# Adjacency and node features stored block by block in DRAM, for a graph layer and 30 scan steps on 8 cores

## The chip, the cores and the metric

The kernel runs on all 8 cores of one Trainium2 chip. Each core takes 2 of the 16 graphs and runs the same program on its own data; the cores exchange nothing. The metric is the device time in microseconds (us) of the slowest core. Engines are named PE (matrix unit), DVE (vector), ACT (scalar with its tables), POOL (gpsimd) and SP (which here only issues transfers); a q behind a name is the engine's sequencer, and PEld is PE's loading of weights.

## The reference, cut to what matters

```
x = x + gnn(layernorm(x), adj, weight, bias)        # x: (16, 512, 128) f32, adj: (16, 512, 512) int32
    masks = (adj == 1..4)                           # R = 4 relations
    h = einsum('rbnm,bmd->rbnd', masks, x)          # sum over neighbours
    y = einsum('rbnd,rdo->bno', h, weight) + bias
x = x + ffn(layernorm(x)):  30 times
    h = h + 0.01 * tanh(h);  h = h * sigmoid(h)
    h = layernorm(h) * ln_w + ln_b
    h = einsum('bsc,dc->bsd', h, W) + b
```

## The kernel before, in words

A core's 2 graphs of 512 nodes are cut into C = 4 chunks (c = 0 to 3) of 256 nodes each; chunks 0 and 1 are graph 0, chunks 2 and 3 graph 1. The nodes that are summed over lie on the 128 partitions, in T = 4 tiles for a graph. A **half** is two of these four tiles. All loads are made by half:

- `load_x(b, half)` (line 216) brings 128 KB of graph b, 128 partitions by 256 floats, so 1 KB for each partition.
- `load_adj(c, half)` (line 220) brings 256 KB of the transposed adjacency, 128 partitions by 512 integers, so 2 KB for each partition.

SP issues all loads in one list: x of graph 0 (2 transfers), adjacency of chunks 0 and 1 (4), x of graph 1 (2), the relation weights `wg` (line 229), the constants (line 230), adjacency of chunks 2 and 3 (4). Each transfer has its own semaphore.

The graph stage, which the loads feed, goes like this. DVE normalises x half by half (`stats_of_x`, `normalise_x` at line 477) and splits it in two half-precision parts (`split_x`, lines 485 and 488). ACT converts each half of the adjacency to bf16 (`convert`, line 397), in chunk order. DVE compares it with 1 to 4 into four masks (`compare`, line 497; `compare_all`, line 504, for chunks 2 and 3). PE multiplies x parts and masks (`sum_masks`, line 314), 4 matmuls for each relation and half. ACT copies the sums out of PSUM (`copy_h`, line 402), PE multiplies them with the relation weights (`times_weights`, line 324). PE also prepares the weights of the scan (`prepare_w2`, lines 293 and 294) once chunk 1's sums are copied out; DVE finishes them (`finish_w`, from line 543), and then comes chunk 0's way into the scan.

Each engine works through a list written out by hand. On DVE it begins: stats (0,0), normalise (0,0), stats (0,1), split (0,0), compare (0,0), normalise (0,1), split (0,1), compare (0,1), compare (1,0), compare (1,1). On ACT: convert 0, convert 1, `copy_h` of chunk 0, convert 2, convert 3, `copy_h` of chunk 1. On PE: 12 warm-up matmuls without data (line 331), the sums of chunk 0 (first halves, then second halves), those of chunk 1, `times_weights` of chunk 0, `prepare_w2`. After that comes the scan, 30 steps over four chunks in a fixed rotation, which loads nothing; at the end each chunk is stored.

Of the kernel before, what the change touches and what calls it, by code (L numbers as in the profile page):

```python
# [12 lines left out]
CORES = 8  # L13
# [42 lines left out]
def build(nc, x, adj_t, gnn_weight, columns, rows, out):  # L56
# [1 line left out]

    P, B, T, D = x.shape
    R = gnn_weight.shape[1]
    N = T * P
    assert D == P and B == 2 and T % 2 == 0
# [3 lines left out]
    CPB = T // TPC  # L68
    C = B * CPB

    HALVES = 2
    HT = T // HALVES
    WARM_UP = 12
    OWN = TPC * P

    with ExitStack() as ctx:
        def sb(name, shape, dt=F32):
            return ctx.enter_context(nc.sbuf_tensor(name, shape, dt))

        def sem(name):  # L80
            return ctx.enter_context(nc.semaphore(name))

        def sems(name, n):
            return [sem(f"{name}_{i}") for i in range(n)]
# [12 lines left out]
        x1 = sb("x1", [P, B, T, D])  # L97
        adj_in = sb("adj_in", [P, C, T, OWN], I32)
# [46 lines left out]

        s_x = [sems(f"s_x{b}", HALVES) for b in range(B)]
        s_adj = [sems(f"s_adj{c}_", HALVES) for c in range(C)]
        s_consts = sem("s_consts")
# [47 lines left out]
        def chunk_of(buf, c):  # L196

            j = c % CPB * TPC
            return buf[:, c // CPB, j:j + TPC]
# [12 lines left out]
        @block.sync  # L212
        def _(sp):
            def load_x(b, half):
                own = slice(half * HT, (half + 1) * HT)
                sp.dma_start(x1[:, b, own], x[:, b, own]).then_inc(s_x[b][half], 16)  # L216

            def load_adj(c, half):
                own = slice(half * HT, (half + 1) * HT)
                sp.dma_start(adj_in[:, c, own], adj_t[:, c, own]).then_inc(s_adj[c][half], 16)  # L220

            for half in range(HALVES):
                load_x(0, half)
            for c in range(CPB):
                for half in range(HALVES):
                    load_adj(c, half)
            for half in range(HALVES):
                load_x(1, half)
            sp.dma_start(wg[:, :, :], gnn_weight).then_inc(s_wg, 16)
            sp.dma_start(consts[:, :], columns).then_inc(s_consts, 16)  # L230
            for c in range(CPB, C):
                for half in range(HALVES):
                    load_adj(c, half)

            for i in range(3):
                sp.wait_ge(s_split, 2 * i + 1)
                if i == 0:
                    sp.wait_ge(s_ones, 3)
                sp.dma_start(bias3[i:i + 1, :], part[i][:, :]).then_inc(s_bias3, 16)
            for c in LAST_ORDER:  # L240
                sp.wait_ge(s_sum[c], 1)
                sp.dma_start(chunk_of(out, c), chunk_of(x1, c)).then_inc(s_out, 16)
            sp.wait_ge(s_out, 16 * C)

        @block.gpsimd
        def _(pool):
# [3 lines left out]
            def graph_rstd1(b):  # L250

                for half in range(HALVES):
                    own = slice(half * HT, (half + 1) * HT)
                    pool.wait_ge(s_var1, b * HALVES + half + 1)
                    nc.gpsimd.tensor_tensor(rstd1[:, b, own], var1[:, b, own], minus_half[:, 0:HT], ALU.pow)\  # L255
                        .then_inc(s_rstd1, 1)
# [31 lines left out]
        def _(pe):  # L288
# [7 lines left out]
            def sum_masks(c, r, halves):  # L296

                b = c // CPB
                for half in halves:
# [11 lines left out]
                    for part_of_x, written in ((x_hi, s_hi), (x_lo, s_lo)):  # L311
                        pe.wait_ge(written, b * HALVES + half + 1)
                        for i in range(half * HT, (half + 1) * HT):
                            last = nc.tensor.matmul(hT_ps[r], part_of_x[:, b, i, :], masks[:, c, r, i, :],  # L314
# [71 lines left out]
        def _(act):  # L386
# [5 lines left out]
            def convert(c):  # L392

                for half in range(HALVES):
                    own = slice(half * HT, (half + 1) * HT)
                    act.wait_ge(s_adj[c][half], 16)
# [276 lines left out]
```

## Time and profile before

| | |
|---|---|
| time, 3 runs | 173.64, 173.85 and 175.55 us, median 173.85 |
| profiled execution | 173.64 us; span of its slowest core (core 4) 171.8 us |
| spans of the 8 cores | 169.2 to 171.8 us |
| busy, slowest core | PE 145.6 us (85%), DVE 154.7 (90%), ACT 132.2 (77%), POOL 104.1 (61%) |
| HBM | 3.08 MB read, 0.52 MB written, 21 GB/s over the span |

The span goes from a core's first to its last instruction; the time is that of the slowest core with what lies around its span, 173.64 - 171.8 = 1.84 us. The page cuts the span into 40 slices of 4.3 us: the DMA engines are busy only in the first four of them and at the end, where the results are stored. In the slices between, DVE stands at 9 tenths or more.

### The profile page before, as it was taken

The numbers are of one execution on the slowest core, as the hardware profiler recorded it, in microseconds if no ns is written. First come the engines' busy times: TensorE is split into PE (matmuls) and PEld (weight loads), VectorE is DVE, ScalarE is ACT, GpSimd is POOL, SyncE is SP. The second block draws the span as 40 slices with busy tenths as digits, with TensorE's granted clock in tenths as the row PEclk, the third lists the DMA queues.
The fourth block names the chain that finished last, engine by engine and source line by source line (L and its number), as shares of the span: only waits on it lengthen the run. The fifth ranks groups of instructions, "written<-read, shape, count | busy, mean of one in ns | idle before, by whom it ended". The sixth has DMA issues, their size and how long they took to land.

```text
span 171.8 us, 3394 instructions; the slowest of 8 cores (169.2 to 171.8 us)
## 1 busy us (share of the span) xinstructions
PE 145.6 (85%) x1048; PEld 116.4 (68%) x1048; DVE 154.7 (90%) x507; ACT 132.2 (77%) x386; POOL 104.1 (61%) x193
## 2 busy tenths in 40 slices
PE   6499989958888888889988888888888888888881
PEld 2178878946777777777777777777677777777750
DVE  2499686779999999999999999999999999999992
ACT  3159133548999999999999999999999999999960
POOL 1203053337777777777777777777777777777761
PEclk9969999999999999999999999999999999999997
DMA  4891000000000000000000000000000000000002
GB/s 86 179 386 71 0 2 0 4 0 2 0 0 4 4 0 0 0 4 0 0 4 0 4 0 0 0 4 0 2 0 0 6 0 0 0 8 0 0 31 92
DMA packets 2708, 3.82 MB, mean 22 GB/s; under 512 B 385, under 2 KB 1538, under 8 KB 2690
## 3 DMA queue, kind: packets, MB, share of 16 engines
q1 hardware_dynamic: 2688, 3.61, 7.1%
q8 instruction: 8, 0.13, 0.3%
q14 instruction: 10, 0.08, 0.1%
q10 hardware_dynamic: 2, 0.00, 0.0%
HBM read 3.08 MB, written 0.52 MB: 21 GB/s over the span
## 4 chain that ended last, share of the span: by engine, by line
DVE 74%; PE 9%; issue 6%; POOL 3%; DMA 3%; ACT 1%; SPq 0%; POOLq 0%; DVEq 0%
DVE psum L616 29%; DVE stats L460 24%; DVE u L603 17%; PE psum L314 6%; DMA adj_in<-adj_t 3%; PE psum L324 2%; POOL rstd L261 2%; DVE var L622 1%; POOL rstd L274 1%; DVE h L528 1%; DVE x L511 1%; ACT tanh_out L413 1%; DVE st L460 1%; SPq L216 0%; DVE x L518 0%
## 5 line engine op out<-in xcount | busy, mean ns | idle before, releaser
L274 POOL TENSOR_TENSOR rstd<-var,minus_half 128x2 f32<-128x2 f32 x120 | 83.8, 698 | 39.8 <-DVE var L622 34.8
L346 PE MATMUL psum<-w,vT 128*128 128x128 f32 x480 | 77.0, 283 | 0.5 <-ACT vT L423 0.5
L346 PEld LDWEIGHTS psum<-w,vT 128*128 128x128 f32 x480 | 62.8, 191 | 5.2 <-ACT vT L423 1.0
L337 PE MATMUL psum<-consts,u 128*128 128x128 f32 x240 | 49.0, 287 | 17.8 <-DVE u L603 17.8
L616 DVE TENSOR_TENSOR psum<-psum,rstd 128x256 f32<-128x256 f32 x120 | 51.6, 430 | 0.9 <-POOL rstd L274 0.8
L460 DVE BATCH_NORM_STATS2 stats<-v 128x6 f32<-128x256 f32 x120 | 51.0, 425 | 1.0 <-ACT v L418 1.0
L418 ACT ACTIVATE v<-u 128x256 f32<-128x256 f32 x120 | 49.5, 413 | 2.6 <-DVE u L603 2.6
L423 ACT ACTIVATE vT<-psum 128x256 f32<-128x256 f32 x120 | 45.9, 382 | 7.1 <-PE psum L337 1.0
L413 ACT ACTIVATE tanh_out<-psum 128x256 f32<-128x256 f32 x116 | 44.2, 381 | 6.2 <-PE psum L355 5.3
L337 PEld LDWEIGHTS psum<-consts,u 128*128 128x128 f32 x240 | 27.0, 141 | 31.0 <-DVE u L603 30.6
L603 DVE SCALAR_TENSOR_TENSOR u<-tanh_out,psum 128x256 f32<-128x256 f32 x116 | 47.3, 408 | 0.1
L355 PE MATMUL psum<-bias,ones 128*128 128x256 bf16 x120 | 33.3, 278 | 1.5 <-DVE psum L616 1.5
L355 PEld LDWEIGHTS psum<-bias,ones 128*128 128x128 bf16 x120 | 11.7, 97 | 6.7 <-DVE psum L616 2.3
L314 PE MATMUL psum<-masks,x_hi 128*128 128x256 f16 x64 | 13.3, 292 | 2.4 <-DVE masks L497 2.4
L270 POOL TENSOR_SCALAR var<-stats 128x2 f32<-128x2 f32 x60 | 13.1, 218 | 2.6 <-DVE stats L460 2.6
L314 PE MATMUL psum<-masks,x_lo 128*128 128x256 f16 x64 | 13.2, 291 | 0.0
L622 DVE TENSOR_SCALAR var<-stats 128x2 f32<-128x2 f32 x60 | 10.2, 170 | 2.1
L402 ACT ACTIVATE hT<-psum 128x256 f32<-128x256 f32 x16 | 5.8, 380 | 6.7 <-PE psum L314 6.5
L261 POOL TENSOR_TENSOR rstd<-var,minus_half 128x2 f32<-128x2 f32 x4 | 4.6, 1160 | 9.9 <-DVE var L465 9.9
L255 POOL TENSOR_TENSOR rstd<-var,minus_half 128x2 f32<-128x2 f32 x4 | 2.7, 696 | 11.2 <-DVE var L465 11.2
L314 PEld LDWEIGHTS psum<-masks,x_hi 128*128 128x128 f16 x64 | 6.5, 105 | 4.2 <-DVE masks L497 2.9
L397 ACT ACTIVATE adjT<-adj_in 128x512 bf16<-128x512 int32 x8 | 4.7, 624 | 5.9 <-DMA adj_in<-adj_t 5.9
(41 smaller groups left out, 61.3 us busy)
## 6 DMA issues: line engine op xcount, KB each, us to landing
adj_in<-adj_t SPq DMA_DIRECT2D x8, 256.0 KB, 7.3
x<-x SPq DMA_DIRECT2D x4, 128.0 KB, 5.6
out<-x SPq DMA_DIRECT2D x4, 128.0 KB, 1.9
wg<-gnn_weight SPq DMA_DIRECT2D x1, 256.0 KB, 7.4
consts<-columns SPq DMA_DIRECT2D x1, 193.0 KB, 7.4
bias<-part SPq DMA_DIRECT2D x3, 0.2 KB, 1.7
ffn_bias<-rows ACTq DMA_DIRECT2D x1, 0.5 KB
```

The source lines that it names most:

```text
L270: nc.gpsimd.tensor_scalar(var[:, c], stats[:, c, :, 2], D * EPS, None, ALU.add).then_inc(s_var[c], 1)
L274: nc.gpsimd.tensor_tensor(rstd[:, c], var[:, c], minus_half[:, 0:TPC], ALU.pow)\
L314: last = nc.tensor.matmul(hT_ps[r], part_of_x[:, b, i, :], masks[:, c, r, i, :], start=(i == 0 and part_of_x is x_hi), stop=(i == T - 1 an ...
L337: last = nc.tensor.transpose(uT_ps[c][:, t, :], u[:, c, t, :], ident)
L346: last = nc.tensor.matmul(h_ps[c][:, t, :], vT[:, c, t, :], w2[:, :], start=(t == 0), stop=(t == TPC - 1))
L355: nc.tensor.matmul(h_ps[c], ones3[:, :], bias3[:, :].unsqueeze(1).broadcast_to([P, TPC, D]), start=False, stop=True, skip_group_check=True ...
L413: nc.scalar.activation(tanh_out[:, c], src, ACT.Tanh).then_inc(s_tanh[c], 1)
L418: nc.scalar.activation(v[:, c], u[:, c], ACT.Silu).then_inc(s_v[c], 1)
L423: nc.scalar.activation(vT[:, c], uT_ps[c], ACT.Silu).then_inc(s_vT[c], 1)
L460: return nc.vector.bn_stats(st.rearrange("p t s -> p (t s)"), src.rearrange("p t d -> p d t"))
L603: nc.vector.scalar_tensor_tensor(out=u[:, c], in0=tanh_out[:, c], scalar=TANH_SHARE, in1=h0[:, c] if step == 0 else h_ps[c], op0=ALU.mult, ...
L616: nc.vector.tensor_tensor(h_ps[c], h_ps[c], over_features(rstd[:, c]), ALU.mult)\
```

## The change

Two arrays are stored in another order in DRAM, by the host, before the launch. The adjacency was (partition, chunk, tile, own node): one transfer picked 2 KB out of every 16 KB, 128 times. It is now (chunk, half, partition, tile, own node): one transfer reads 256 KB that lie in one piece. x was (partition, graph, tile, feature): one transfer picked 1 KB out of every 4 KB, 128 times. It is now (graph, half, partition, tile, feature): 128 KB in one piece. What arrives where on the chip is the same; so are the number, the size, the destination and the order of the transfers, and every other instruction. The weights, the constants and the output are laid out as before. Two constants of `build` are now read off the shape, so that each later line is numbered one less.

```diff
-    P, B, T, D = x.shape
+    B, HALVES, P, HT, D = x.shape
+    T = HALVES * HT
...
-    HALVES = 2
-    HT = T // HALVES
...
             def load_x(b, half):
                 own = slice(half * HT, (half + 1) * HT)
-                sp.dma_start(x1[:, b, own], x[:, b, own]).then_inc(s_x[b][half], 16)
+                sp.dma_start(x1[:, b, own], x[b, half]).then_inc(s_x[b][half], 16)
...
             def load_adj(c, half):
                 own = slice(half * HT, (half + 1) * HT)
-                sp.dma_start(adj_in[:, c, own], adj_t[:, c, own]).then_inc(s_adj[c][half], 16)
+                sp.dma_start(adj_in[:, c, own], adj_t[c, half]).then_inc(s_adj[c][half], 16)
...
-    x_split = np.asarray(x).reshape(CORES, B, T, P, D).transpose(0, 3, 1, 2, 4)
-    adj_split = np.asarray(adj).reshape(CORES, 2 * B, N // 2, T, P).transpose(0, 4, 1, 3, 2)
+    x_split = np.asarray(x).reshape(CORES, B, 2, T // 2, P, D).transpose(0, 1, 2, 4, 3, 5)
+    adj_split = np.asarray(adj).reshape(CORES, 2 * B, N // 2, 2, T // 2, P).transpose(0, 1, 3, 5, 4, 2)
```

## Rows read from the trace of the kernel before

**Rows 1.** Spans of the cores, with the mean granted clock of PE.
```profile
core 0: 169.2 us, clock 0.995
core 1: 169.9 us, clock 0.995
...
core 4: 171.8 us, clock 0.983
...
core 6: 170.7 us, clock 0.991
```

**Rows 2.** Timeline, core 4: start us, us, engine, line, out<-in, count, idle before.
```profile
7.54 0.63 ACT L397 ACTIVATE adjT<-adj_in 128x512 bf16<-128x512 int32 x1 [4.80 <-DMA adj_in<-adj_t]
...
8.55 0.39 PE L314 MATMUL psum<-masks,x_hi 128*128 128x256 f16 x2 [2.42 <-DVE masks L497]
```

**Rows 3.** Timeline, DVE: start of line 543 on cores 0, 1, 4, 6.
```profile
17.37 0.28 DVE L543 TENSOR_TENSOR bias<-psum,ffn_bias 1x128 f32<-1x128 f32 x1 [0.30 <-PE psum L294]
...
18.09 0.28 DVE L543 TENSOR_TENSOR bias<-psum,ffn_bias 1x128 f32<-1x128 f32 x1 [0.59 <-PE psum L294]
...
19.81 0.28 DVE L543 TENSOR_TENSOR bias<-psum,ffn_bias 1x128 f32<-1x128 f32 x1 [1.59 <-PE psum L294]
...
18.76 0.28 DVE L543 TENSOR_TENSOR bias<-psum,ffn_bias 1x128 f32<-1x128 f32 x1 [0.30 <-PE psum L294]
```

**Rows 4.** Windows, core 4: stretch, busy (instructions), granted clock, DMA share, GB/s.
```profile
2.00:3.00 1.00, 1.00 (x3) 0.30 (x2) 0.00 (x0) 0.73 (x2) 0.00 (x0) 1.00 0.78 247
3.00:5.00 2.00, 2.00 (x6) 0.76 (x5) 0.96 (x4) 0.00 (x0) 0.69 (x1) 1.00 0.59 83
5.00:7.00 2.00, 1.13 (x4) 0.25 (x2) 1.37 (x5) 0.00 (x0) 0.70 (x1) 1.00 0.87 120
7.00:9.00 2.00, 0.45 (x4) 0.42 (x5) 0.80 (x4) 0.63 (x1) 0.00 (x0) 0.98 1.00 308
9.00:12.00 3.00, 3.00 (x16) 2.13 (x15) 2.93 (x14) 1.89 (x3) 0.00 (x0) 0.50 1.07 389
```

**Rows 5.** Windows, core 5.
```profile
7.00:9.00 2.00, 1.80 (x16) 1.49 (x16) 1.93 (x9) 0.47 (x1) 0.00 (x0) 1.00 0.92 81
...
12.00:13.00 1.00, 1.00 (x12) 0.90 (x10) 0.96 (x5) 0.42 (x2) 0.00 (x0) 1.00 1.04 390
```

**Rows 6.** The page's counts of DMA packets, and of the load and store queue.
```profile
DMA packets 2708, 3.82 MB, mean 22 GB/s; under 512 B 385, under 2 KB 1538, under 8 KB 2690
...
q1 hardware_dynamic: 2688, 3.61, 7.1%
```

**Rows 7.** Timeline, core 1, first conversion, first sums, second masks and sums.
```profile
5.23 0.63 ACT L397 ACTIVATE adjT<-adj_in 128x512 bf16<-128x512 int32 x1 [2.50 <-DMA adj_in<-adj_t]
...
6.62 0.39 PE L314 MATMUL psum<-masks,x_hi 128*128 128x256 f16 x2 [1.09 <-DVE masks L497]
...
8.38 0.89 DVE L497 TENSOR_SCALAR masks<-adjT 128x512 f16<-128x512 bf16 x4
...
8.73 0.39 PE L314 MATMUL psum<-masks,x_hi 128*128 128x256 f16 x2 [0.19 <-DVE masks L497]
```

**Rows 8.** Timeline, core 0, second masks and sums.
```profile
9.18 2.51 DVE L497 TENSOR_SCALAR masks<-adjT 128x512 f16<-128x512 bf16 x12
...
9.52 0.39 PE L314 MATMUL psum<-masks,x_hi 128*128 128x256 f16 x2 [0.19 <-DVE masks L497]
```

**Rows 9.** Timeline, core 1, conversions and copies ahead of line 293.
```profile
13.34 2.62 ACT L397 ACTIVATE adjT<-adj_in 128x512 bf16<-128x512 int32 x4 [1.22 <-DMA adj_in<-adj_t]
...
15.87 1.19 ACT L402 ACTIVATE hT<-psum 128x256 f32<-128x256 f32 x4
...
17.20 0.46 PE L293 MATMUL psum<-wT_scaled,centre 128*128 128x128 f32 x2 [0.39 <-ACT hT L402]
```

**Rows 10.** Timeline, core 6, first conversion and first sums.
```profile
7.79 0.63 ACT L397 ACTIVATE adjT<-adj_in 128x512 bf16<-128x512 int32 x1 [5.02 <-DMA adj_in<-adj_t]
...
8.80 0.39 PE L314 MATMUL psum<-masks,x_hi 128*128 128x256 f16 x2 [2.18 <-DVE masks L497]
```

## The prediction, as it was written before the changed kernel ran

> **What bounds the kernel now.** I read the spans of the cores first. They differ by 2.6 us, from 169.2 on core 0 to 171.8 on core 4 [rows 1], though all run one program; so something that is not in the program sets part of the time, and the slowest core decides. Next the timelines of several cores, for the first instruction by which the difference is complete. That is line 543 on DVE, where the scan's weights are finished: it starts at 17.37, 18.09, 19.81 and 18.76 us on cores 0, 1, 4 and 6 [rows 3]. Span less start is 169.2 - 17.37 = 151.83 us, 151.81, 151.99 and 151.94 [rows 1, 3]. What follows line 543, nearly all of it the scan, thus takes 151.9 us within 0.1 on every one of them. **The whole question is when line 543 starts.**
>
> Ahead of it stand the loads. On core 4 ACT's first conversion waits 4.80 us for the first half of chunk 0's adjacency, and starts at 7.54; PE, done with its warm-up, stands idle for 2.42 us and sums from 8.55 [rows 2]. On core 1 the same half is there at 5.23 and PE sums from 6.62 [rows 7]. The reader is to see that the transfers, not the engines, differ.
>
> Then the windows, for what the transfers do in that time. Core 4 loads at 247 GB/s from 2 to 3 us, when only x is under way; at 83 from 3 to 5 and 120 from 5 to 7, the first four microseconds of adjacency; at 308 and then 389 afterwards. In the slow stretch its DMA engines are still 0.59 and 0.87 busy [rows 4]: packets are under way and take long. Core 5 has a late fit of it, 81 GB/s from 7 to 9 us at a share of 0.92, then 390 [rows 5]. As a sum: 3.61 MB went through the queue in 7.1% of the span, 12.2 us for each of the 16 engines [rows 6]; at 389 GB/s [rows 4] they would take 9.3. Some 2.9 us for each engine are stall, nearly all before 10 us.
>
> **The change, part by part.** It removes no instruction, adds none, and moves none: the lists of all engines, SP's ten rows among them, are the same but for line numbers. So issue costs, waits and order stay; only the addresses that a transfer reads from change.
>
> Packets: would a source in one piece make fewer, larger ones? The counts say no. Between 2 and 8 KB there are 2690 - 1538 = 1152 packets [rows 6], nine times 128: eight halves of adjacency and `wg`, whose 256 KB are in one piece in DRAM already. Its rows of 2 KB travel one by one like the others. I cost this at nothing, from either side, as the destination still has rows of 2 KB on 128 partitions.
>
> Full rate: adjacency of chunks 2 and 3, still 2 KB out of every 16, comes at 389 and 390 GB/s on both cores 4 and 5 [rows 4, 5]. Once it runs, the stride costs nothing; there is no gain there.
>
> Start-up: no row shows a block of adjacency in one piece, so I bound the effect. The upper bound is that all stall goes; the nearest row for it is x at 247 GB/s, with a step of 4 KB [rows 4], which is coarser than the new adjacency (2 KB). The lower bound is that nothing changes, for which the nearest row is chunk 2 and 3's full rate at the old step. Beyond that bound a loss is possible and is a rival below. I take the upper bound, for one reason: the rate falls at the point in time where the 16 KB step begins on core 4, while x ahead of it, just as new to the core, was read at three times the rate. The chunks that come at full rate do so when the 16 engines have drifted apart and work on different transfers; at the start all walk through one transfer together.
>
> What that is worth: with no stall the first half lands by 5.2 us as on core 1, perhaps sooner, but sooner is hidden, because DVE still has to normalise and split x. On core 1 PE begins at 6.62 and the second masks at 8.38, with no wait of DVE before them [rows 7]. On core 0, the best of all, they come at 9.18, and PE's second sums at 9.52 against 8.73 [rows 8, 7]. From there core 0 waits little, 0.30 us before line 543 [rows 3]. So shift core 0 by 9.52 - 8.73 = 0.79: line 543 at 16.58, span 16.58 + 151.9 = 168.5, time 168.5 + 1.84 = 170.3. Eight cores scatter by a tenth or two even then: **170.4 us**. That is 3.2 under the profiled execution's 173.64 and 3.4 (2.0%) under the median of 173.85; the two stand 0.2 apart, and I leave it so.
>
> Core 4's part of it has two pieces. Its PE ran at half clock from 9 to 12 us, granted 0.50, that is 1.2 GHz in place of 2.4, after an idle stretch of 2.42 us [rows 4, 2]. Core 6 started PE even later, at 8.80, after 2.18 us idle [rows 10], and its line 543 is 1.05 earlier [rows 3]. So the lost clock cost core 4 1.05 + 0.25 = 1.3 us; the other 1.9 us or so are the late data. Both go if the data are there at 5.2.
>
> What is late next: DVE's own list ahead of the second masks, then PE's 48 matmuls behind them. The store at the end is untouched.
>
> The Trainium skill speaks against this change: its page "DMA: Bandwidth & Descriptors", section "Latency and other measured facts", puts the loss from a row pitch of a large power of two at 2 MiB and more and still lists 207 GB/s at 512 KiB, so that at 16 KiB there would be nothing to win, and the sum would stay at 173.8. The full rate of chunks 2 and 3 agrees with that; the start-up is what it leaves open.
>
> **The rivals.**
>
> *Nothing changes.* The stall is not one of addresses but of the start: 16 engines on each of 8 cores begin to read at the same time. For it: core 5's stall from 7 to 9 comes when core 4 already has 308 GB/s [rows 5, 4], as if cores took turns; and the full rate at the old step. Against it: x at 247 GB/s in the same start. The first landing and the lost clock stay a matter of luck with eight cores: 173.8, between 173.2 and 174.5. By the page's rule above it would come out here.
>
> *Half of it: the stall moves to later transfers.* Chunk 0 lands early, but a stall of the same size now comes with chunks 2 and 3. This is core 1 as it is: its last conversions start at 13.34 after a wait and its `copy_h` only at 15.87, behind them in ACT's list, so that PE waits 0.39 for line 293 [rows 9] and line 543 is at 18.09. Then 18.09 + 151.9 + 1.84 = 171.8. If one core remains like core 6, without the lost clock, 170.7 + 1.84 = 172.5. So 171.7 to 172.5.
>
> *Slower.* Sixteen engines inside one block of 256 KB get in each other's way more than they do spread over 2 MB, and each new block stalls anew. The place is the first conversion, the price is the delay and, beyond about 2.3 us of idle PE (between core 6's 2.18 and core 4's 2.42), 1.3 us of lost clock. If the first half landed at 9.3 on one core instead of 7.54, its line 543 would be at 19.81 + 1.8 = 21.6, the time 175.4; from there on it is slower by over 1%. Say 176. Against it: `wg` and the constants are in one piece, and the stretch that holds them ran at 389 GB/s [rows 4].
>
> **How the numbers follow.** All stall gone 0.42, half of it 0.15, nothing 0.30, slower 0.13. A measurement of this kernel can tell about 1% from no change, that is 172.1 and 175.6. Faster is 0.42 and 0.10 of the half case, 0.52; within 1% is 0.05 of it and 0.30, 0.35; slower 0.13. The range goes from 170.0 (x too lands a little sooner) to 174.8, which takes in the case of no change with its scatter and leaves out most of the slower one. The likeliest case alone is 170.0 to 171.0.
>
> **What would show it.** Right: ACT's first conversion at 5.3 us or earlier on all eight cores; over 200 GB/s from 3 to 7 us; no granted clock of 0.50 before 20 us; line 543 at 16.5 to 16.8 everywhere; spans within half a microsecond of each other. The packets between 2 and 8 KB are still 1152. Wrong: any core whose first conversion starts after 6.5; a stretch under 120 GB/s before 10 us; a wait for adjacency behind 12 us. If line 543 is early and the span isn't, the 151.9 us of the scan are not as fixed as I take them.

## The result, and the profile after

The changed kernel takes 172.33 us in the median of 12 runs, beside 174.45 us for the kernel before in 12 runs; the ratio is 0.9916, 95% interval 0.9887 to 0.9945. By the ratio it is faster by 0.8%, less than half of the 2.0% forecast. The first three runs of the kernel before had a median of 173.85; all twelve lie 0.6 higher. Ratios here and below leave out executions in which one die ran disturbed or that took over 1.5% more than the fastest of the same kernel, which is why this one is nearer to 1 than the medians of all twelve, 172.33 / 174.45 = 0.988. Each experiment's ratio is against the kernel before on the same chip.

The profiled execution took 172.37 us. Its cores (span, mean granted clock of PE), beside [rows 1]:

```profile
core 0: 169.9 us, clock 0.989
core 1: 170.6 us, clock 0.989
...
core 3: 169.0 us, clock 0.991
core 4: 170.0 us, clock 0.991
```

Where the scan's weights are finished (line 542 now, 543 before), beside [rows 3], from the timelines of cores 0, 1, 3 and 4:

```profile
17.12 0.28 DVE L542 TENSOR_TENSOR bias<-psum,ffn_bias 1x128 f32<-1x128 f32 x1 [0.77 <-PE psum L293]
...
17.67 0.28 DVE L542 TENSOR_TENSOR bias<-psum,ffn_bias 1x128 f32<-1x128 f32 x1 [0.30 <-PE psum L293]
...
17.02 0.28 DVE L542 TENSOR_TENSOR bias<-psum,ffn_bias 1x128 f32<-1x128 f32 x1 [1.01 <-PE psum L293]
...
18.03 0.28 DVE L542 TENSOR_TENSOR bias<-psum,ffn_bias 1x128 f32<-1x128 f32 x1 [1.39 <-PE psum L293]
```

On all eight cores it starts between 17.02 and 18.03, 17.43 in the mean, where it was 17.37 to 19.81 and 18.21. The forecast was 16.58. Cores 0 and 1 show a second thing: span less start is 169.9 - 17.12 = 152.8 and 152.9 us, not 151.9. Core 1, with a span of 170.6, is the one that sets the time; its first half of adjacency was the last of the eight to come:

```profile
6.70 1.97 ACT L396 ACTIVATE adjT<-adj_in 128x512 bf16<-128x512 int32 x3 [3.97 <-DMA adj_in<-adj_t]
```

The windows of core 4, beside [rows 4] (stretch, busy, granted clock, DMA share, GB/s):

```profile
3.00:5.00 2.00, 2.00 (x6) 0.76 (x5) 1.08 (x4) 0.00 (x0) 0.69 (x1) 1.00 0.45 65
5.00:7.00 2.00, 1.77 (x6) 0.43 (x5) 1.74 (x8) 0.63 (x1) 0.69 (x1) 1.00 1.05 236
7.00:9.00 2.00, 1.78 (x16) 1.35 (x14) 1.89 (x9) 0.91 (x2) 0.00 (x0) 1.00 1.03 343
9.00:12.00 3.00, 2.90 (x27) 2.60 (x28) 2.97 (x15) 2.18 (x6) 0.12 (x1) 1.00 1.01 317
```

The stall is shorter, not gone: 65 GB/s from 3 to 5 us, then 236 where there were 120. But from 9 to 12 us the rate is 317 in place of 389, at nearly the same share of busy engines (1.01 and 1.07). Over the eight cores it is 296 to 348 there, where it was 299 to 389. The means of the eight cores, before and now, are 163 and 130 GB/s from 3 to 5 us, 180 and 289 from 5 to 7, 216 and 278 from 7 to 9, 356 and 316 from 9 to 12: the first two microseconds of the stall are no better, what follows is, and the end is slower. The packets are what they were (the page's counts are the same, number for number).

What that does to the work is seen in core 4's timeline, ACT's conversions of chunks 2 and 3, its copies of chunk 1, and PE's line 292, beside [rows 9]:

```profile
13.30 2.62 ACT L396 ACTIVATE adjT<-adj_in 128x512 bf16<-128x512 int32 x4 [1.86 <-DMA adj_in<-adj_t]
15.82 1.19 ACT L401 ACTIVATE hT<-psum 128x256 f32<-128x256 f32 x4
17.15 0.46 PE L292 MATMUL psum<-wT_scaled,centre 128*128 128x128 f32 x2 [0.85 <-ACT hT L401]
```

and in the chain of waits of core 3, the fastest (start us, us, what):

```profile
6.96 7.29 DMA adj_in<-adj_t
14.27 0.63 ACT adjT L396
14.90 1.10 ACT hT L401 x4
16.00 0.14 issue
16.14 0.46 PE psum L292 x2
```

The last half of the adjacency, issued at 6.96, lands at 14.3. ACT converts it, only then copies chunk 1's sums, and PE and DVE wait for those. On core 3 the first half had come at 5.0, PE was done early and it gained nothing from that.

The clock, from the windows of core 0 later on:

```profile
34.00:36.00 2.00, 0.72 (x7) 0.44 (x6) 1.38 (x5) 1.26 (x5) 0.07 (x1) 1.00 0.00 0
36.00:38.00 2.00, 1.99 (x12) 1.80 (x12) 2.00 (x7) 1.29 (x5) 1.61 (x3) 0.64 0.02 4
38.00:40.00 2.00, 2.00 (x11) 1.54 (x10) 1.44 (x5) 1.30 (x4) 1.02 (x3) 0.51 0.00 0
```

PE is busy for 0.72 of 2 us from 34 on, and then gets half the clock (1.2 GHz) for some 3.4 us. Cores 0, 1 and 7 had it, and no other; they are the three with 152.8 or 152.9 us behind line 542. PE was busy for 0.72, 0.82 and 0.72 us of that stretch on them; cores 2, 3 and 5 had the same 0.72 and kept their clock.

### The profile page after: what moved, and what is told of

Same layout as the page of the kernel before. It is cut to its first block, busy times and chain, and to the rows that moved or that the text cites. A ratio compares the mean times of both kernels' runs of the same rounds, so it can differ in the third digit from the quotient of the medians.

```text
span 170.6 us, 3394 instructions; the slowest of 8 cores (169.0 to 170.6 us)
## 1 busy us (share of the span) xinstructions
PE 145.9 (86%) x1048; PEld 116.8 (68%) x1048; DVE 155.1 (91%) x507; ACT 132.3 (78%) x386; POOL 104.1 (61%) x193
## 4 chain that ended last, share of the span: by engine, by line
DVE 74%; PE 9%; issue 6%; POOL 3%; DMA 3%; ACT 2%; SPq 0%; POOLq 0%; DVEq 0%
DVE psum L615 28%; DVE stats L459 23%; DVE u L602 16%; PE psum L313 4%; DMA adj_in<-adj_t 3%; PE psum L323 2%; POOL rstd L260 2%; PE psum L345 2%; DVE var L621 1%; POOL rstd L273 1%; PE psum L336 1%; ACT tanh_out L412 1%; DVE h L527 1%; DVE x L510 1%; DVE masks L496 1%
## 5 line engine op out<-in xcount | busy, mean ns | idle before, releaser
L345 PE MATMUL psum<-w,vT 128*128 128x128 f32 x480 | 78.0, 286 | 0.5 <-ACT vT L422 0.5
L345 PEld LDWEIGHTS psum<-w,vT 128*128 128x128 f32 x480 | 63.6, 193 | 5.5 <-ACT vT L422 1.4
L336 PEld LDWEIGHTS psum<-consts,u 128*128 128x128 f32 x240 | 27.5, 143 | 30.5 <-DVE u L602 30.0
L313 PE MATMUL psum<-masks,x_hi 128*128 128x256 f16 x64 | 12.2, 273 | 1.3 <-DVE masks L496 1.3
L313 PE MATMUL psum<-masks,x_lo 128*128 128x256 f16 x64 | 12.2, 273 | 0.0
L313 PEld LDWEIGHTS psum<-masks,x_hi 128*128 128x128 f16 x64 | 6.0, 98 | 3.3 <-DVE masks L496 2.5
```

Of the source, the lines that this page charges most:

```text
L336: last = nc.tensor.transpose(uT_ps[c][:, t, :], u[:, c, t, :], ident)
L345: last = nc.tensor.matmul(h_ps[c][:, t, :], vT[:, c, t, :], w2[:, :], start=(t == 0), stop=(t == TPC - 1))
```

## The experiments

My theory after the result had three parts: the blocks shorten the early stall; they lower the later rate, so that the last landing stays late and holds line 542 through ACT's list; and a clock drop in the scan's first steps adds 0.9 us to some cores. Rivals were that only one of the two arrays matters, that the pitch as a power of two or the first access to memory makes the stall, and that PE's own list sets line 542.

**One array at a time.** `adj_only` is the kernel before with

```diff
-                sp.dma_start(adj_in[:, c, own], adj_t[:, c, own]).then_inc(s_adj[c][half], 16)
+                sp.dma_start(adj_in[:, c, own], adj_t[c, half]).then_inc(s_adj[c][half], 16)
```

and the host's order to match.

> Only the adjacency is stored block by block; x keeps its 4 KB row pitch. The changed kernel showed two things: chunk 0's first half comes earlier (first conversions at 5.0 to 6.7 us on the eight cores, before 5.2 to 7.8), and the later rate is lower (about 300 GB/s from 9 to 12 us, before 389). Theory A (the adjacency's addresses make both): as the changed kernel, first conversions 5.0 to 6.7, 280 to 330 GB/s from 9 to 12 us, line 543's counterpart at 17.0 to 18.0, time 171.5 to 173. Theory B (x's layout has a share, as the stalls of 1 KB packets grew): the later rate comes back to over 350 GB/s, or the early landing is lost.

`x_only` is the changed kernel with that line, and the host's, turned back.

> Only x is stored block by block; the adjacency keeps its 16 KB pitch. Theory A: as the kernel before, with first conversions scattered between 5 and 8 us, 380 to 400 GB/s on most cores from 10 to 13 us, time 173.5 to 175. Theory B: the early landing of the changed kernel (all cores under 6.8 us) shows here too, time near 172.5.

Ratios: adjacency alone 0.9921 (0.9877 to 0.9965), x alone 0.9944 (0.9913 to 0.9975), both 0.9916. The intervals overlap, so the gain can't be shared out between them by time. The traces tell more. With adjacency in blocks and x not, all eight first conversions lie close together but late, 6.4 to 7.4 us, after 19 to 87 GB/s from 3 to 5 us. With x in blocks and adjacency not, they start at 5.1 to 6.5, but on four cores the rate from 7 to 9 us is 112 to 140, and the last adjacency packets end late, at 14.3 to 15.8. Theory A fails, as it gave x no share. Theory B fits the landings (early only with x in blocks) and misses the time of `x_only`, 173.35. From 9 to 12 us `adj_only` reads 375 to 387 GB/s on cores 0 to 2 and 296 to 343 on the others, `x_only` 261 to 336, though its adjacency lies as before. So the lower rate in that stretch is not a matter of the adjacency's blocks alone. Windows of core 0, first `adj_only`, then `x_only`:

```profile
3.00:5.00 2.00, 2.00 (x6) 0.76 (x5) 0.90 (x4) 0.00 (x0) 0.69 (x1) 1.00 0.70 67
9.00:12.00 3.00, 2.81 (x26) 2.28 (x25) 2.93 (x14) 2.00 (x5) 0.00 (x0) 1.00 1.04 375
```

```profile
3.00:5.00 2.00, 2.00 (x6) 0.76 (x5) 1.09 (x4) 0.00 (x0) 0.69 (x1) 1.00 0.89 237
7.00:9.00 2.00, 1.87 (x18) 1.45 (x16) 1.93 (x9) 0.00 (x0) 0.00 (x0) 1.00 0.89 112
9.00:12.00 3.00, 2.21 (x21) 1.74 (x19) 1.82 (x10) 2.21 (x6) 0.00 (x0) 1.00 0.92 284
```

**The pitch.** `padded` keeps the old layout, with 2 KB behind each partition's 16:

```diff
+    adj_split = np.pad(adj_split, ((0, 0), (0, 0), (0, 512)))
```

> The kernel before with 2 KB of padding behind each partition's 16 KB of adjacency, so that the pitch is 18 KB. If the early stall comes from a pitch that is a power of two, it goes: over 200 GB/s from 3 to 7 us, first conversions at 5.3 us or earlier on all cores, and the later rate of 389 GB/s stays; line 543 at 16.6, time 170.5 to 171.5. If it comes from spreading a transfer over 2 MB (or from the start as such), it stays as before: first conversions between 5 and 8 us, 174.

0.9967 (0.9946 to 0.9988). First conversions at 6.7 to 7.4 us on all cores, 20 to 90 GB/s from 3 to 5 us, then 242 to 331. The stall did not go; a pitch of a power of two is not its cause, as far as 18 KB in place of 16 can tell. What went is the late fit of some cores (81 to 118 GB/s from 7 to 9 us on cores 1, 2, 5 and 7 before, 277 to 329 on all here).

**The first access.** `touch` is the kernel before with one transfer more, ahead of all others on ACT:

```diff
+            act.dma_start(touched[:, :], adj_t[:, 0, 0, 0:16]).then_inc(s_touch, 16)
```

> The kernel before (all layouts old), with one more transfer issued by ACT at the very start: 64 bytes from each partition's 16 KB of adjacency, 128 pieces over the whole 2 MB, that nothing reads. If the stall at 3.3 us is the first access to a region of memory, it comes with this transfer, beside x's, and the adjacency itself then loads at over 200 GB/s from 3 to 7 us, with first conversions at 5.0 to 5.6 us or x a little later; 172 us. If it is the collision of many 2 KB pieces, it stays: under 160 GB/s from 3 to 5 us on half of the cores, 174 us.

1.0038 (1.0000 to 1.0077), no help. The stall stayed, as on core 1 in the windows:

```profile
3.00:5.00 2.00, 2.00 (x8) 0.84 (x7) 0.85 (x3) 0.27 (x2) 0.69 (x1) 1.00 0.61 81
5.00:7.00 2.00, 0.45 (x3) 0.00 (x0) 1.48 (x6) 0.00 (x0) 0.69 (x1) 1.00 0.85 163
```

**Fewer cores.** `solo_before` and `solo_after` launch on core 0 alone, `pair_before` and `pair_after` on cores 0 and 1:

```diff
-    res = run_bass_kernel_spmd(nc, loads, core_ids=list(range(CORES)))
+    res = run_bass_kernel_spmd(nc, loads[:1], core_ids=[0])
```

> The kernel before, launched on core 0 alone (the other 14 graphs are left out). If the early stall is a matter between cores, it is gone: over 250 GB/s from 3 to 5 us and 380 to 400 from then on, all adjacency by 11 us, line 543 at 16.6, span 168.5. If one core alone has it, as with a first access or with its own 16 engines' addresses, the first conversion is again between 5.2 and 7.8 us and the rate from 3 to 5 us under 200 GB/s.

> The changed kernel on core 0 alone (the other 14 graphs are left out). The kernel before, alone, loads 388 GB/s from 7 to 9 us and has all adjacency by 12.0 us. If reading in blocks is slower by itself, the rate is about 300 GB/s from 7 to 9 us here too. If it is slower only when other cores read as well, it is 380 to 400 GB/s here, all adjacency by 11.5 us, span 168.5.

> The kernel before on cores 0 and 1 alone (12 graphs left out). With all eight, one core of each two neighbours (1 of 0 and 1, 5 of 4 and 5) has its stall late while the other runs at full rate. If the stall is a matter between two neighbours, it is here as with eight cores: one core under 200 GB/s from 3 to 5 us, the other under 150 from 7 to 9 us, spans 169.2 to 170. If it needs more cores, both are as the single core: over 250 GB/s from 3 to 5 us, spans 168.6.

> The changed kernel on cores 0 and 1 alone (12 graphs left out). With eight cores it reads 296 to 348 GB/s from 9 to 12 us, where the kernel before on the same two cores reads 371 to 383. If the neighbour makes it, the rate from 9 to 12 us is 300 to 330 here too and the last adjacency lands at 14 to 14.7 us. If it takes more than the neighbour, it is 370 or more and the last lands by 13.

Core 0 alone, the kernel before, windows:

```profile
3.00:5.00 2.00, 2.00 (x6) 0.76 (x5) 0.95 (x4) 0.00 (x0) 0.69 (x1) 1.00 0.92 261
5.00:7.00 2.00, 1.19 (x7) 0.46 (x6) 1.93 (x9) 1.53 (x3) 0.82 (x1) 1.00 0.99 329
7.00:9.00 2.00, 1.81 (x17) 1.39 (x16) 1.93 (x9) 0.98 (x2) 0.00 (x0) 1.00 1.06 388
```

The same with core 1 beside it, core 0 and then core 1:

```profile
3.00:5.00 2.00, 2.00 (x6) 0.76 (x5) 0.96 (x4) 0.00 (x0) 0.69 (x1) 1.00 0.94 201
5.00:7.00 2.00, 1.15 (x7) 0.41 (x6) 1.93 (x8) 1.20 (x2) 0.69 (x1) 1.00 0.97 202
7.00:9.00 2.00, 1.81 (x18) 1.39 (x16) 1.93 (x9) 0.06 (x1) 0.00 (x0) 1.00 0.84 122
```

```profile
3.00:5.00 2.00, 2.00 (x6) 0.76 (x5) 1.05 (x4) 0.00 (x0) 0.69 (x1) 1.00 0.84 139
5.00:7.00 2.00, 1.46 (x4) 0.30 (x2) 1.28 (x5) 0.00 (x0) 0.70 (x1) 1.00 0.87 154
7.00:9.00 2.00, 0.37 (x4) 0.34 (x5) 0.73 (x4) 1.22 (x2) 0.00 (x0) 1.00 1.02 341
```

Each of these launches is one execution. Alone, in the old layout, the core has line 543 at 16.67 and a span of 168.6: all that I had hoped for from the blocks, with no change of layout. With one more core the whole picture of eight is there, one core first, the other late, spans 169.3 and 171.7. **The stall is contention between cores at the start**: no core of the two launches alone has it, and all six of the three launches in twos do (each has a stretch of two microseconds at 151 GB/s or less before 9 us; alone none is under 261 from 3 to 9). What the cores contend for is not shown. It isn't the rate that they reach later: from 3 to 5 us the two move 201 + 139 = 340 GB/s, from 12 to 13 us 393 + 377 = 770 (sums over windows that each count from their own core's start). The Trainium skill says that the two cores of a pair share a domain of about 716 GB/s and that a change bound by transfers is to be tried with both at work ("HBM Reference", section "Specifications (TRN2)"). The second is borne out here, as core 0 alone would have shown nothing of the matter; the figure is passed by the measured 770, if cores 0 and 1 are such a pair and start together.

The later rate: the changed kernel alone reads 330 GB/s from 7 to 9 us (the kernel before 388), and with core 1 beside it the two read 320 and 324 from 9 to 12 (before 383 and 371). First core 0 alone, then core 0 of the two:

```profile
7.00:9.00 2.00, 1.81 (x18) 1.38 (x16) 1.93 (x9) 0.71 (x2) 0.00 (x0) 1.00 0.94 330
```

```profile
9.00:12.00 3.00, 2.92 (x27) 2.63 (x28) 2.97 (x15) 1.91 (x5) 0.13 (x1) 1.00 1.00 320
```

The 330 does not show that blocks are slower by themselves. By the order and the sizes of the transfers, much of what core 0 loads from 7 to 9 us is the relation weights and the constants, which lie as before. From 3 to 7 us the changed kernel is ahead, 291 and 364 GB/s against 261 and 329. From 9 to 11 us only adjacency of chunks 2 and 3 is left, first in the old order, then in blocks:

```profile
9.00:10.00 1.00, 1.00 (x11) 0.90 (x10) 1.00 (x6) 0.48 (x2) 0.00 (x0) 1.00 1.02 361
10.00:11.00 1.00, 1.00 (x11) 0.90 (x10) 1.00 (x6) 0.90 (x3) 0.00 (x0) 1.00 1.05 399
```

```profile
9.00:10.00 1.00, 1.00 (x12) 0.90 (x10) 1.00 (x6) 0.69 (x2) 0.00 (x0) 1.00 1.01 367
10.00:11.00 1.00, 1.00 (x11) 0.90 (x10) 1.00 (x5) 0.89 (x4) 0.00 (x0) 1.00 0.96 367
```

By 9 us both have loaded 2.2 MB, and from 12 to 13 us both load nothing. So a core alone gains and loses little by the blocks over the whole of its loads; the clearly lower later rate needs a second core, as the stall does.

One launch was meant for two cores that are no neighbours, with `core_ids=[0, 4]`:

> The kernel before on cores 0 and 4 alone (12 graphs left out). On cores 0 and 1 it stalled as with eight: 201 and 139 GB/s from 3 to 5 us, one of them 122 from 7 to 9. If the stall belongs to neighbours, cores 0 and 4 both look like core 0 alone: over 250 GB/s from 3 to 5 us, 380 from 7 to 9, all adjacency by 12.1 us, spans 168.4 to 168.8. If any second core brings it, at least one is at or under 200 GB/s from 3 to 5 us and over 169.2 us.

Its trace names the two cores 0 and 1, so where they sat is not known, and it can't tell neighbours from any two cores. It showed the stall again: 108 GB/s from 3 to 5 us on core 1 (span 169.1), 139 from 7 to 9 on core 0 (169.9). Whether it takes neighbours stays open.

**Blocks only where they help.** `hybrid` reads x and graph 0's adjacency in blocks, graph 1's from a second array in the old order (2 KB pieces, at a step of 8 KB in place of 16):

```diff
+                src = adj_t[c, half] if c < CPB else adj_late[:, c - CPB, own]
```

> x and graph 0's adjacency (chunks 0 and 1) block by block, graph 1's adjacency (chunks 2 and 3) as a separate array with 1 KB rows' order of before, 2 KB pieces at a pitch of 8 KB. If the low later rate of the changed kernel comes from reading chunks 2 and 3 in blocks, the rate from 10 to 13 us is 370 to 400 GB/s, the last adjacency lands by 13.5 us in place of 14.3, line 543's counterpart starts at 16.6 to 17.3, spans lose another 0.4 and the time is 171.5 to 172. If it comes from the blocks of chunks 0 and 1 or from the first touch of new data, the rate stays at 300 and the times are those of the changed kernel, 172.3.

0.9864 (0.9832 to 0.9896), median 171.67; the interval just overlaps that of the changed kernel. The rate from 9 to 12 us is 338 to 376 on seven cores (262 on core 3), the last adjacency packets end at 13.6 to 14.7, line 543's counterpart at 16.67 to 17.81 on seven cores and 18.63 on core 7. From 10 to 13 us, the stretch that the expectation named, it is 249 to 372 GB/s (mean 320), against 300 to 342 (315) in the changed kernel and 324 to 400 (380) in the kernel before. So the old order for chunks 2 and 3 did not bring the old rate back, and what lowers it stays open; the last packets come some 0.4 us earlier. Core 2's windows:

```profile
9.00:12.00 3.00, 3.00 (x29) 2.69 (x30) 2.93 (x15) 2.09 (x5) 0.30 (x1) 1.00 1.03 375
12.00:13.00 1.00, 1.00 (x12) 0.89 (x10) 1.00 (x5) 0.65 (x2) 1.00 (x2) 1.00 0.82 311
```

**ACT's list.** `act_order` is the changed kernel with

```diff
-            convert(3)
             for r in range(R):
                 copy_h(1, r)
+            convert(3)
```

> The changed kernel with one change in ACT's list: chunk 1's sums are copied out before chunk 3's adjacency is converted, so that line 543's counterpart no longer hangs on the last adjacency. In the changed kernel the last conversion starts at 14.3 to 14.6 us and the copies follow it. If the last landings set line 543's counterpart (17.0 to 18.0 us), it comes to 16.5 to 16.8 on every core whose second masks are at 8.7 or earlier, spans without a clock drop are 168.4 to 168.8, and the median 171.0 to 171.8. If PE's own list sets it, nothing moves: 17.0 to 18.0.

0.9860 (0.9797 to 0.9922), median 171.28, with the transfers as late as ever. Core 4's timeline:

```profile
12.52 1.30 ACT L396 ACTIVATE adjT<-adj_in 128x512 bf16<-128x512 int32 x2 [1.20 <-DMA adj_in<-adj_t]
13.73 1.19 ACT L401 ACTIVATE hT<-psum 128x256 f32<-128x256 f32 x4
14.78 1.17 ACT L396 ACTIVATE adjT<-adj_in 128x512 bf16<-128x512 int32 x2
16.01 0.39 PE L292 MATMUL psum<-wT_scaled,centre 128*128 128x128 f32 x2
```

The copies stand ahead of the last conversions, PE no longer waits for them, and line 542 comes at 16.6 to 17.2 on all cores, where it was 17.0 to 18.0. That the late end of the loads held it there is thereby shown; the ratios, 0.986 and 0.992, point the same way, though their intervals overlap.

**The clock.** `fill` is the changed kernel with five matmuls without data in PE's idle stretch:

```diff
+                if c == 3 and step == 0:
+                    for _ in range(FILL):
+                        nc.tensor.matmul(warm_ps, ones3[:, :], ones3[:, :].unsqueeze(1).broadcast_to([P, T, P]),
+                                         start=True, stop=True)
                 pe.wait_ge(s_u[c], step + 1)
```

> The changed kernel with five matmuls without data on PE in the idle stretch of 1.3 us near 34.4 us, ahead of chunk 3's first transposition. In the changed kernel three of eight cores had half the granted clock for 3.4 us from 36.8 us on, after that stretch, and took 152.8 to 152.9 us behind line 542 in place of 151.9. If the idle stretch brings the drop, no core shows a clock of 0.50 between 30 and 45 us, all take 151.8 to 152.0, the slowest span falls to 170.0 or less, and the median by about 0.7 to 171.6. If it is a drop of another cause, it stays and the time is 172.3.

Core 0's window, beside the same stretch above:

```profile
34.00:36.00 2.00, 1.80 (x12) 0.93 (x11) 1.34 (x4) 1.19 (x4) 0.14 (x1) 1.00 0.00 0
```

PE is busy for 1.80 us in place of 0.72, and no core lost its clock between 30 and 45 us: all eight take 151.7 to 152.0 us behind line 542. The median, 172.19 (ratio 0.9893, 0.9812 to 0.9974), hardly moved, and the 171.6 expected did not come: the profiled execution had another drop, at 9.0 us on core 7, whose first conversion was late (6.97). Nor does one trace show that the matmuls keep the clock, as the traces of the kernel before, of `touch` and of `hybrid` have no such drop without them. In all traces of eight cores it is 10 cores of 72 without the five matmuls and none of 24 with them, which supports the mechanism and does not prove it.

**All of it.** `best` has the hybrid layout, ACT's list, the filling and 14 warm-up matmuls; `hybrid_order` leaves out the matmuls; `old_layout_rest` is `best` on the old layout.

> Everything that helped together: x and graph 0's adjacency block by block, graph 1's adjacency in a second array at an 8 KB pitch, chunk 1's sums copied out before chunk 3 is converted, five matmuls without data ahead of the idle stretch at 34.4 us, and 14 instead of 12 warm-up matmuls. If the three effects add, no clock drop shows on any core between 8 and 45 us, line 543's counterpart is at 16.6 to 17.1, every span is 168.4 to 169.1, and the median 170.4 to 171.0, 1.9% under the kernel before. If they overlap, 171.3 as with the order alone.

> The same without the added matmuls: layouts and ACT's list alone. The clock drops stay, on one or a few of the eight cores in most executions, at 36 to 39 us or at 8 to 10 us, 0.9 to 1.3 us each. So if the drops cost the slowest core something, the median is 0.3 to 0.8 us above the other kernel's, 170.9 to 171.6; if other scatter decides, both have the same time.

> The best kernel's other parts on the old layout: ACT's list, five filling matmuls, 14 warm-up matmuls; x and adjacency as in the kernel before. The layout's own worth is the difference from 170.97. If the first landings (5.2 to 7.8 us under the old layout) and PE's clock after them decide, it is 172.3 to 173.5, with spans from 168.8 to 171. If the list and the clock were all that mattered, 171.0 to 171.5.

`best`: 0.9801 (0.9761 to 0.9841), median 170.97, six executions from 170.83 to 171.09. Its slowest and fastest core:

```profile
core 4: 169.3 us, clock 0.990
...
core 7: 168.7 us, clock 0.997
```

`hybrid_order`: 0.9811 (0.9759 to 0.9862). Of its seven executions the ratio takes five, from 170.63 to 171.62, the same within the scatter, so the added matmuls are not shown to bring time. The two others took 173.46 and 174.98. The first of them is the profiled one: on core 2 the first half came late, at 6.70 us, PE stood idle for 2.18 us and had half the clock from 7.9 us on and again from 38.6, and the span was 171.7. Whether the matmuls would have prevented that is not shown. In the executions that the ratios take, two of `hybrid_order`'s 40 spans had a mean clock of 0.989 or less, of `best`'s 48 none, of the changed kernel's 88 nine, of the kernel before's 400 (in 50 executions) 131. `old_layout_rest`: 0.9994 (0.9949 to 1.0040). The list and the matmuls bring nothing without the layout; in the profiled execution the first half still lands as late as 8 us on one core. Core 6, first conversion and first sums:

```profile
8.04 1.32 ACT L402 ACTIVATE adjT<-adj_in 128x512 bf16<-128x512 int32 x2 [5.26 <-DMA adj_in<-adj_t]
9.05 0.39 PE L315 MATMUL psum<-masks,x_hi 128*128 128x256 f16 x2 [2.13 <-DVE masks L502]
```

Its clock was halved from 9.9 us on, after 2.13 us of idle PE; that is less than the 2.18 of core 6 in [rows 10], which kept it. In `fill` core 7 lost it after 1.94. So the length of the idle stretch alone does not decide, and the 2.3 us that the prediction put between the two cases do not part them.

## Why the prediction was wrong

- *What bounds the kernel*: right. Line 543 tells the span, in all kernels here: 151.7 to 152.3 us remain behind it wherever no clock drop follows. The prediction took this remainder as fixed. It is not; a drop at 36.8 us or so adds 0.9. **This term was missing**: 1.0 of the 2.1 us between 170.3 and 172.37, as the slowest core of the profiled execution was one that had it. Nothing ties it to the change: the kernel before had it on no core of its profiled execution, `padded`, in the old order, on three.
- *Packets as before*: right, the counts are the same.
- *Start-up: all stall goes*: **this is the step that failed.** I took the upper bound for a fact on all eight cores. First conversions came from a mean of 6.5 to 5.7 us, the latest from 7.79 to 6.70; I had said 5.3 or earlier everywhere. From 3 to 5 us the eight cores read less than before. The reason I gave, the step of the addresses, is not borne out: alone, a core reads at the old step without the stall, padding does not remove it, and x in blocks has a share in the early landing. In its place the runs show contention between cores, which the blocks leave: 130 GB/s in the mean from 3 to 5 us with eight cores at work, 291 with one.
- *Full rate: no gain there*: true, but I looked at what the old pitch costs at full rate (nothing) and did not ask what the change would. From 9 to 12 us the mean of the eight cores fell from 356 to 316 GB/s, for a reason that stays open. The last adjacency packets end at 14.1 to 15.1 us, as before at 13.9 to 15.1, and on seven cores they hold line 542 through ACT's list: DVE's wait ahead of it, 0.30 us where PE's own list decides, is 0.77 to 1.39 there. The row was misread too: by 9 us core 4 had loaded 1.27 MB, and ahead of graph 1's x come 1.31, so that 9 to 12 us is mainly that x, the weights and the constants. The reading holds by core 4's 389 GB/s from 12 to 13.
- *The sum*: line 543 was to be at 16.58; it is 17.67 on core 1, the slowest, 1.1 late, and this by its first half, which came at 6.70 (DVE's wait is the usual 0.30). Core 0 before (6.40, 17.37), core 6 before (7.79, 18.76) and core 1 now all start the line 10.97 us after their first conversion. So to reach 16.58 that conversion must start at 5.6, if nothing else holds the line. On core 4 it started at 5.85 and the line came at 18.03, 1.2 later than by this count, as PE waited for the copies; on cores 0 and 3, 17.1 and 17.0, it was the late end too. With 16.58 + 151.9 the sum is right for a core alone: 16.46 and 168.3 in the changed kernel.
- *The lost clock near 9 us*: right for the profiled execution; none of the eight cores had it. It is rarer, not gone. In the traces the cores that had it, and no others, have a mean clock of 0.986 or less. Such were 117 of 400 spans of the kernel before and 0 of 88 of the changed one, but 2 of 8 in the changed kernel's twelfth execution, of 174.80 us, and 2 of 32 in `fill`, which has the same layout. The mean span fell by 1.0 us (170.5 to 169.5), the slowest core's by 1.9 (172.3 to 170.4), over 50 executions of the kernel before and 11 of the changed one. That the clock is most of this is likely by the counts; no run shows it by itself.
- *The rivals*: nearest is "half of it", at its chance of 0.15. Its mechanism (late conversions ahead of `copy_h`) came on core 4, whose 18.03 would make 171.8. Its time, 171.7 to 172.5, came by luck: core 1, which set it, had no such wait, but a late first half and a lost clock in the scan. The rival "nothing changes" had the right cause of the stall, cores that disturb each other, and drew the wrong end from it. The Trainium skill puts the loss from a row pitch of a large power of two at 2 MiB and more ("DMA: Bandwidth & Descriptors", section "Latency and other measured facts"). The full rate at 16 KB, 389 GB/s, agrees. The 173.8 that the prediction drew from it did not come; the gain that there was lies in the order of the landings.
- *The range* held the time; the likeliest case, 170.0 to 171.0, did not.

## What to carry to other kernels

When several cores start by loading, a rate below the steady one is first to be tested by launching one core alone: what vanishes then is contention, and here a layout in one piece moved most of it and removed little. Judge a layout by the first landing and the last one, each with what waits for it; a change that brings the first forward is paid back if an in-order list ties early work to the last. Where the slowest of eight cores counts, one late landing with idle PE behind it costs more than its own length, through the clock.

## What the hardware showed that I had not expected

- Blocks of 256 KB in one piece were read no faster at full rate than 2 KB pieces at a 16 KB step: 367 and 367 GB/s against 361 and 399, from 9 to 10 and 10 to 11 us, with one core at work. With two, the kernel with the blocks read 320 against 383 from 9 to 12; why is not settled.
- Two cores together moved 340 GB/s at the start and 770 later, the engines being busy 0.94 and 0.84 of the time in the first case. Why the start is worse for two is not settled.
- A PE busy for 0.72 or 0.82 of 2 us inside the scan was followed by half the clock on three cores of eight; cores 2, 3 and 5, with 0.72, kept it. With five added matmuls no core of 24 lost it there.
